# Routing from the transposed input, with rows, statistics and weights taken per expert

### What is the reference?

```python
def _L0_ffn_ref(x, wg, W1, b1, W2, b2):      # x is the layer-normed input
    logits = xf @ wg
    scores = jax.nn.softmax(logits, axis=-1)
    top1 = jnp.argmax(scores, axis=-1)
    combine_w = jnp.take_along_axis(scores, top1[:, None], axis=1)[:, 0]
    rank = ...                               # position among the rows of its expert
    valid = rank < capacity
    ...
    h = jax.nn.gelu(jnp.einsum('ecd,edf->ecf', eb, W1) + b1[:, None, :], approximate=False)
    y = jnp.einsum('ecf,efd->ecd', h, W2) + b2[:, None, :]
    out_flat = jnp.where(valid[:, None], gathered, 0.0) * combine_w[:, None]

x = x + 0.5 * _L0_ffn_ref(_layernorm(x), wg, W1, b1, W2, b2)
x = x + _L0_attn_ref(_layernorm(x), Wq, bq, Wk, bk, Wv, bv, Wo, bo)
x = x + 0.5 * _L0_ffn_ref(_layernorm(x), wg, W1, b1, W2, b2)
```

### What does the change do?

The first layer is routed from `x_t` alone; all 16 transposed blocks get room of their own, and the rows of `x` are no longer loaded there. The gate weights are widened from 10 to 96 columns (`wgw`), of which 8 are used. The margins of the logits to the greatest one go to a small DRAM tensor `lgt`. Experts gather their rows from `x` and the margins from `lgt`. Mean and variance are formed for the gathered rows on VectorE, the power on GpSimd, and the softmax weight with a tanh on ScalarE and five VectorE steps. `x` is copied to `x1` from DRAM to DRAM, and results are scattered there. TensorE gets filler products (`busy`). The second layer's `xg` route stays.

```diff
         def logits_ps(n):
-            return bank[6 + n % 2][:, 0:PG * LW].rearrange("p (t e) -> p t e", t=PG)
+            return bank[6 + n % 2][:, 0:PG * E].rearrange("p (t e) -> p t e", t=PG)
+
+        def logits_wide(u, i):
+            a = (2 * (u % TC) + i) * E
+            return bank[6 + u // TC % 2][:, a:a + WIDE]
...
-            transposed(0)
+                sp.dma_start(xt[u], x_t[bass.ds(u * P, P)].rearrange("p (k n) -> p k n", k=KD)).then_inc(s_xt[u], 16)
+
             sp.dma_start(wgs[:], wg).then_inc(s_wg, 16)
-            for u in range(1, NX):
+            for u in range(U):
                 transposed(u)
...
+            def margins(n):
+
+                t0, w = groups(n)
+                sp.wait_ge(rt_pick, picked(n, 2))
+                sp.dma_start(lgt_rows[:, t0:t0 + w, :], dl0[:, t0:t0 + w, :]).then_inc(s_lg, 16)
+
...
+            weights1(Turn(0, 0, 0))
...
+            for n in range(PN):
+                margins(n)
...
             for ffn in range(2):
-                sp.wait_ge(s_xg, 16 * (PN, PN + NG)[ffn])
+                if ffn == 1:
+                    sp.wait_ge(s_xg, 16 * NG)
                 biases(Turn(ffn, 0, 0))
                 sp.wait_ge(e_xa[0], 16 * GA * (Turn(ffn, 0, 0).n + 1))
+                if ffn == 0:
+                    sp.wait_ge(s_lg, 16 * PN)
+                    sp.dma_start(w2_first, w12[0:P, KD * F:]).then_inc(e_raw2, 16)
                 biases(Turn(ffn, 0, 1))
                 sp.wait_ge(e_xs[0], 16 * (ST - GA) * (Turn(ffn, 0, 0).n + 1))
                 if ffn == 0:
                     weights1(Turn(0, 0, 1))
+                    for c in range(0, C, 2):
+                        part = slice(TC * c, TC * c + 2 * TC)
+                        sp.dma_start(x1_rows[:, part], x_rows[:, part]).then_inc(s_copy, 16)
                     sp.wait_ge(p_lo, 1)
                 weights2(Turn(ffn, 0, 1))
                 with sp.Fori(0, E // 2 - 1) as i:
...
+                width = (D, ROW)[n]
+                g_.indirect_dma_start(out=xs[0:rows, b, j, 0:width], out_offset=None, in_=(x, xg)[n],
                                       in_offset=bass.IndirectOffsetOnAxis(
                                           ap=row_idx[0:rows, e * ST + j:e * ST + j + 1], axis=0),
                                       bounds_check=N - 1, oob_is_err=False).then_inc((e_xa if j < GA else e_xs)[b], 16)
+
+            def gather_margins(e, j):
+
+                rows = P if j < ST - 1 else TAIL
+                g_.indirect_dma_start(out=xs[0:rows, e % 2, j, LOG:MEAN], out_offset=None, in_=lgt,
+                                      in_offset=bass.IndirectOffsetOnAxis(
+                                          ap=row_idx[0:rows, e * ST + j:e * ST + j + 1], axis=0),
+                                      bounds_check=N - 1, oob_is_err=False).then_inc(e_lg[e % 2], 16)
+
+            def slots_rstd(e, gi):
+
+                t0, t1 = GROUPS[gi][2:]
+                pool.wait_ge(e_ve, 2 * e + gi + 1)
+                v = xs[:, e % 2, t0:t1, RSTD]
+                g_.tensor_tensor(v, v, half[:, 0:t1 - t0], ALU.pow).then_inc(e_rs, 1)
 
             def scattered(y):
 
...
+                if ffn == 1:
+                    pool.wait_ge(s_xg, 16 * NG)
                 for e in range(EC):
                     for j in range(ST):
                         gather(ffn, e, j)
+                        if ffn == 0 and (e, j) == (0, SURE - 1):
+                            slots_rstd(0, 0)
+                    if ffn == 0:
+                        if e == 0:
+                            pool.wait_ge(s_lg, 16 * PN)
+                        for j in range(ST):
+                            gather_margins(e, j)
+                            if e == 0 and j == GA:
+                                slots_rstd(0, 1)
+                if ffn == 0:
+                    pool.wait_ge(s_copy, 16 * C // 2)
                 if ffn == 1:
                     pool.wait_ge(s_x2st, 16 * C)
                 first, end = NY * E * ffn, NY * E * (ffn + 1)
                 for y in range(first, end + 2):
                     if y < end:
+                        e, p = y // NY % E, y % NY
+                        if ffn == 0 and p < 2 and e + 1 < E:
+                            slots_rstd(e + 1, p)
                         scatter(ffn, y)
-                        if y // NY % E + EC < E:
-                            gather(ffn, y // NY % E + EC, y % NY)
+                        if e + EC < E:
+                            gather(ffn, e + EC, p)
+                            if ffn == 0:
+                                gather_margins(e + EC, p)
                     if y >= first + 2:
                         scattered(y - 2)
                     if ffn == 0 and y == end - (ST - 2):
                         rstd(a_ve, a_rs, 0, 0, 2)
 
...
-            def row_variance(g, c):
-
-                act.wait_ge(r_mn, g + 1)
-                act.wait_ge(s_x[c], 16)
-                for t in range(TC * c, TC * c + TC):
-                    after(act, r_var, variances(c) + t - TC * c)
-                    s_.activation(junk, xe[:, t, 0:D], ACT.Square, bias=xe[:, t, MEAN:MEAN + 1], scale=-1.0,
-                                  accum_out=xe[:, t, RSTD:RSTD + 1]).then_inc(r_var, 1)
-
...
+            def slots_tanh(x):
+
+                act.wait_ge(e_od, x.g + 1)
+                s_.activation(odds[:], odds[:], ACT.Tanh, scale=0.5).then_inc(e_th, 1)
...
+            def slots_stats(x, gi):
+
+                b, (t0, t1) = x.b, GROUPS[gi][2:]
+                landed(x, gi)
+                for j in range(t0, t1):
+                    v_.bn_stats(stats[:, j - t0, :], xs[:, b, j, 0:D]).then_inc(e_st, 1)
+                dve.wait_ge(e_st, ST * x.g + t1)
+                dve.sem_inc(e_sd, 1)
+                for j in range(t0, t1):
+                    v_.bn_aggr(xs[:, b, j, MEAN:RSTD + 1], stats[:, j - t0, :]).then_inc(e_ag, 1)
+                dve.wait_ge(e_ag, ST * x.g + t1)
+                v = xs[:, b, t0:t1, RSTD]
+                v_.tensor_scalar(v, v, EPS, None, ALU.add).then_inc(e_ve, 1)
+
+            def slots_margins(x):
+
+                dve.wait_ge(e_lg[x.b], 16 * ST * (x.n + 1))
+                dve.wait_ge(e_rs, 2 * x.g + 2)
+                v_.tensor_tensor(odds[:], xs[:, x.b, :, LOG:MEAN],
+                                 xs[:, x.b, :, RSTD].unsqueeze(2).broadcast_to([P, ST, E]), ALU.mult).then_inc(e_od, 1)
+
+            def slots_weights(x):
+
+
+                dve.wait_ge(e_th, x.g + 1)
+                v_.tensor_scalar(odds[:], odds[:], -1.0, 1.0, ALU.mult, ALU.add).then_inc(e_wt, 1)
+                dve.wait_ge(e_wt, 5 * x.g + 1)
+                v_.reciprocal(odds[:], odds[:]).then_inc(e_wt, 1)
+                dve.wait_ge(e_wt, 5 * x.g + 2)
+                v_.tensor_reduce(total_w[:], odds[:], AX.X, ALU.add).then_inc(e_wt, 1)
+                dve.wait_ge(e_wt, 5 * x.g + 3)
+                v_.tensor_scalar(total_w[:], total_w[:], 4.0, -2.0 * E, ALU.mult, ALU.add).then_inc(e_wt, 1)
+                dve.wait_ge(e_wt, 5 * x.g + 4)
+                v_.reciprocal(xs[:, x.b, :, WGT], total_w[:]).then_inc(e_wt, 1)
+
+            def slots_z(x, gi, ffn):
 
                 b, (c0, c1, t0, t1) = x.b, GROUPS[gi]
-                if gi == 0:
-                    dve.wait_ge(e_xa[b], 16 * GA * (x.n + 1))
-                else:
-                    dve.wait_ge(e_xs[b], 16 * (ST - GA) * (x.n + 1))
+                landed(x, gi)
...
+            for w in (wgw, wgc):
+                q = v_.tensor_tensor(w[:, :, 0:E], wgs[:], bank[4][:, 0:E].unsqueeze(1).broadcast_to([P, KD, E]),
+                                     ALU.subtract)
+                q.then_inc(s_wgc, 1)
...
             for g in range(PN):
-                row_means(g)
-                for i in range(PICK - 3):
+                for i in range(CHOOSE):
                     pick(g, i)
                 if g > 0:
-                    add_rows(g - 1)
+                    for i in range(PLACE):
+                        place(g - 1, i)
+                if g > 1:
+                    add_rows(g - 2)
                 for i in range(SLOT):
                     slot(g, i)
-                for c in (2 * g, 2 * g + 1):
-                    if c == C - TWIN:
-                        continue
-                    row_deviation(c)
-                if g == PN - 2:
-                    row_stats(C - TWIN)
-                    w1_lo(Turn(0, 0, 0), 0)
-                pick(g, PICK - 3)
-                place(g, 0)
-                pick(g, PICK - 2)
-                pick(g, PICK - 1)
-                for i in range(1, PLACE):
-                    place(g, i)
+            for i in range(PLACE):
+                place(PN - 1, i)
+            add_rows(PN - 2)
             for ffn in range(2):
                 route_end(ffn)
                 first = Turn(ffn, 0, 0)
                 if ffn == 0:
-                    w1_lo(first, 1)
+                    for k in range(KD):
```

(151 more changed lines are left out.)

63 lines of the change are left out of this document (34 added, 29 removed).

### What does the profiler show before the change?

The page is one execution under the profiler, slowest core; times in us unless marked ns, Lnnn a source line. Parts: engine busy times, 40 slices in busy tenths (PEclk is TensorE's granted clock), DMA queues, the critical chain, the costliest instruction groups (busy, mean ns, idle before and its releaser), DMA issues.

```text
span 660.1 us, 14782 instructions
## 1 busy us (share of the span) xinstructions
PE 606.1 (92%) x4554; PEld 583.1 (88%) x4555; DVE 433.3 (66%) x1100; ACT 418.6 (63%) x943; POOL 275.5 (42%) x279
## 2 busy tenths in 40 slices
PE   7847899999999999978999998689999999999993
PEld 6835899999999999967998897489999999999993
DVE  1565585866767768637788868458575786676841
ACT  1653666767766877636777775287468668576740
POOL 1226324454454761333243422343446465445122
PEclk9997799999999999989999998699999999999997
DMA  9983333325335433137112022332343352433000
GB/s 288 373 324 106 142 98 109 118 101 183 101 103 165 123 114 123 57 90 246 43 56 100 33 100 100 134 118 98 103 162 90 125 174 59 155 113 98 25 19 19
DMA packets 35131, 80.65 MB, mean 122 GB/s; under 512 B 8964, under 2 KB 23436, under 8 KB 29952
## 3 DMA queue, kind: packets, MB, share of 16 engines
q1 hardware_dynamic: 26368, 63.13, 28.9%
q0 software_dynamic: 8704, 16.79, 8.0%
HBM read 61.16 MB, written 23.74 MB: 129 GB/s over the span
## 4 chain that ended last, share of the span: by engine, by line
PE 77%; DVE 8%; ACT 5%; DMA 4%; issue 3%; POOL 1%; DVEq 0%; ACTq 0%; POOLq 0%; SPq 0%
PE bank L1241 23%; PE bank L1242 23%; PE bank L1243 23%; PE bank L1246 4%; ACT shapes L528 2%; DMA xe<-xg,row_idx 1%; DMA xg<-xe 1%; ACT xe L545 1%; PE bank L1256 1%; PE bank L1317 1%; DVE at_lo L844 1%; DMA xg<-xe,row_idx 1%; PE bank L1473 1%; DVE w1l L882 1%; POOL xe L444 0%
## 5 line engine op out<-in xcount | busy, mean ns | idle before, releaser
L545 ACT ACTIVATE xe<-bank,b1s 128x256 f32<-128x256 f32 (+1 forms) x256 | 126.8, 495 | 98.9 <-PE bank L1243 98.3
L917 DVE TENSOR_TENSOR lo_part<-xe,hi_part 128x256 fp32r<-128x256 f32 (+1 forms) x256 | 111.6, 453 | 99.8 <-ACT hi_part L551 99.8
L1241 PE MATMUL bank<-w2h,hi_part 128*128 128x256 f32 (+1 forms) x584 | 165.9, 284 | 0.9 <-DVEq L949 0.9
L1242 PE MATMUL bank<-w2l,hi_part 128*128 128x256 f32 (+1 forms) x584 | 165.1, 283 | 0.0
L1243 PE MATMUL bank<-w2h,lo_part 128*128 128x256 f32 (+1 forms) x584 | 164.6, 282 | 0.0
L1241 PE MATMUL bank<-zth,w1h 128*128 128x256 f32 (+1 forms) x512 | 154.7, 302 | 6.1 <-DVE ztl L908 6.1
L1243 PE MATMUL bank<-zth,w1l 128*128 128x256 f32 (+1 forms) x512 | 153.6, 300 | 0.0
L1242 PE MATMUL bank<-ztl,w1h 128*128 128x256 f32 (+1 forms) x512 | 153.1, 299 | 0.0
L450 POOL DMA_INDIRECT xe<-xg,row_idx x96 | 118.9, 1239 | 41.5 <-issue 28.4
L551 ACT CAST hi_part<-xe 128x256 fp32r<-128x256 f32 (+1 forms) x256 | 110.4, 431 | 12.8 <-ACT xe L545 2.3
L1241 PEld LDWEIGHTS bank<-w2h,hi_part 128*128 128x128 f32 (+1 forms) x584 | 108.8, 186 | 1.9 <-issue 1.1
(11 more groups left out here) (170 smaller groups left out, 1019.3 us busy)
## 6 DMA issues: line engine op xcount, KB each, us to landing
raw<-w SPq DMA_DIRECT2D x31, 1024.0 KB, 5.2
xg<-xe SPq DMA_DIRECT2D x7, 1072.0 KB, 5.1
arena<-x_t SPq DMA_DIRECT2D x16, 256.0 KB, 4.2
xe<-x SPq DMA_DIRECT2D x8, 512.0 KB, 6.0
out<-xe SPq DMA_DIRECT2D x8, 512.0 KB, 2.9
xe<-xg SPq DMA_DIRECT2D x7, 512.0 KB, 6.8
xe<-b SPq DMA_DIRECT2D x16, 128.0 KB, 3.1
xe<-xg,row_idx POOLq DMA_INDIRECT x96, 3.8
```

The costliest lines, as they stand in the source:

```text
L545: s_.activation(h, bank[2 + i % 4][:, 0:c1 - c0], ACT.Gelu, bias=b1s[:, x.b, f:f + 1]).then_inc(e_g, 1)
L917: v_.tensor_tensor(hl[:, f, c0:c1], hbuf[:, i % NH, 0:c1 - c0], hh[:, f, c0:c1].bitcast(F32), ALU.subtract).then_inc(e_hl, 1)
L1241: t_.matmul(o, ah, bh, start=first, stop=False)
L1242: t_.matmul(o, ah, bl, start=False, stop=False)
```

### What were the times without the change?

| what | value |
|---|---|
| time, median of 3 runs (lowest, highest) | 659.54 us (658.10, 660.37) |
| the profiled execution's own time, its span | 661.85 us, 660.1 us |
| busy share PE, DVE, ACT, POOL | 92%, 66%, 63%, 42% |
| bytes moved by DMA | 80.65 MB |
| ScalarE squares, L528, before 62 us | x28, 14.2 us, 508 ns each |
| gate product, L1256 | x128, 28.3 us |
| statistics of one tile on VectorE, L753 | 411 ns each |
| issue of a gather on GpSimd, L450 | x96, 1239 ns each |

### Did it help?

The kernel now needs 4.3% more time.

The changed kernel took 687.41 us (median of 4 runs, 686.75 to 690.44) against 659.95 us for the kernel before: a ratio of 1.043, 95% interval 1.039 to 1.047. It is 27.5 us slower, where 17 us faster was forecast.

What follows compares the result with a forecast made beforehand. First-layer routing was taken to bound the first 62 us, TensorE the rest. 659.5 us less 20 at the start plus 3 allowed gave 642.5 us, range 634 to 654; faster 0.88, same 0.04, slower 0.08.

Steps and rivals of the forecast that it cites:

- The start gains 20 us: Before the first expert product: routing without the x load and row write-out starts that product near 42 us, not 62.2.
- most of it should hide: First expert loop: added VectorE (3.5 us) and GpSimd (6 us) work per expert mostly hides while TensorE is busy all 30.
- 3 us allowed for the loop: Allowance of 3 us in all, named after the partly hidden loop work, x copy ahead of second w2, and late first w2.
- five more gathers: First expert loop, GpSimd: five added gathers per expert, about 6 us, beside 14.3 of 30 us busy before.
- VectorE's added work of 3.5 us per expert: First expert loop: statistics and five weight steps add about 3.5 us of VectorE per expert, mostly hidden.
- The strongest way to slower: Expert loop: statistics wait for GpSimd's queued power, TensorE idles 3 us on eight experts, w2 delayed: 665 us; slower 0.08.
- The table reloads in that rival: Expert loop, part of the 665 us case: ScalarE reloads tables around each tanh; no separate size; slower 0.08.
- The copy of `x` and the late w2: DRAM copy of x queues ahead of second expert's w2, first's w2 is prepared late; within the 3 us allowed in all.

### Why was the prediction wrong?

The main cause of the slowdown, 687.4 us against 660.0, is GpSimd's in-order queue in the first expert loop. The change put eight more steps in it for every expert: six gathers of margins and two powers, one of which TensorE's next rows wait for. With the power formed on VectorE instead and nothing else changed the kernel took 662.3 us, with the margin gathers left out instead 664.2 us, and with both gone 656.9 us. In the traces the loop from the first product to the attention is 225.8 us before, 269.5 after and 237.2 with both gone: 32.3 of the 43.7 us that the loop lost. Of the other 11.4 us, 11.1 are the statistics and weight steps of the gathered rows, nearly all on VectorE: with those left out as well the loop took 226.1 us and the kernel 642.6 us.

Point by point:

- **The start gains 20 us: right.** Forecast was the first product at 42 us instead of 62.2; it came at 41.7. The sum's terms held: the gate product was to be done by 22 us (its last instruction starts at 21.2; it stepped at 116 ns, 109 were counted), the last group's choice of expert was to come at 24 (24.2), the row indices at 30.5 (29.3), the norming at 39 (38.7).
- **The step that failed: "most of it should hide", with 3 us allowed for the loop.** The loop lost 43.7 us. It was argued from busy shares: VectorE 20.4, GpSimd 14.3 of 30 us. For GpSimd the count was too low and the reading was wrong. The count: five more gathers were priced at 6 us per expert. The change adds six (`int(N / E * 1.25) + 1` is a capacity of 641 rows, so six tiles per expert, not 513 rows and five) and two powers, and GpSimd was busy 23.4 us per expert after it, against 14.0 before. That a stretch of 30 us has 20.5 us busy, near the 14.3 + 6 of the forecast, is luck: the turn had grown to 33 us. Each of the 18 transfers also has about 0.3 us of issue that is not counted as busy, and one gather per expert took 3.2 to 3.6 us (median of all: 1.03). So the queue was occupied 29 us per expert, where the loop before did one in 28.2. The reading: before the change nothing in the loop that TensorE needed soon came from GpSimd's arithmetic; after it, a power of 0.75 us stood behind those transfers, and TensorE waited up to 6.8 us each time, 28.5 us in seven waits.
- **VectorE's added work of 3.5 us per expert: size too low, and not hidden.** Its rows, with GpSimd's parts gone, are 10.7 (statistics) + 3.1 (aggregates) + 8.9 (margins and weights, six small groups, and the two EPS steps) = 22.7 us for five experts, 4.5 each. With ScalarE's tanh it made the loop 11.1 us longer although VectorE was busy only 21.4 of 30 us in one stretch of it. In that kernel TensorE waited 6.4 us for low parts and 4.6 us for normed rows of VectorE, 11.0 in all, where before the change it waited 0.2 us for both: steps were placed ahead of those that TensorE wants.
- **The strongest way to slower was named, at 665 us:** the norming of the rows held up by the power behind scatters and gathers, TensorE idle 3 us per expert. The mechanism is what happened; its price was half of it, 22.5 us over the forecast where the kernel was 44.9 over. The idle time itself was near, 24 us forecast and 28.5 us in seven waits of up to 6.8; left out were VectorE's share (11.1 us) and restarts at a lower clock, whose part no run separates. The chance of 0.08 was far too low for a dependence that could be read off the program: a wait of TensorE's chain on the queue that issues every transfer.
- **The table reloads in that rival did not occur.** Between 60 and 310 us the trace after has one table load of ScalarE, at the start of the attention, as the trace before has. By the Trainium skill (ScalarE: Activation LUTs, "Table sets: the hidden batching unit") tanh is listed in the sets of exp and of sigmoid, gelu is the anchor of another set, and functions of different sets cost a load each; here tanh stands between gelus with none, so the measurement decides.
- **The copy of `x` and the late w2: about nothing, as far as the runs show.** With all else removed, ScalarE waited 5.9 us once for the second expert's weights, and the whole loop was 0.3 us longer than before.
- Moving the power two triplets of transfers (scatter, gather of rows, gather of margins) earlier in the queue, which looks like the repair, made it 712.5 us: GpSimd then stood up to 6.7 us waiting for VectorE's variance, with gathers behind that VectorE in turn needed. This change of order did not repair the full queue; no run has another order.

What remains of the balance: behind the loop the kernel after is 2.3 us longer (374.4 against 372.1). No run isolates this; the other five kernels with the change have 373.2 to 374.9 there.

### What carries over to other kernels?

Before giving a small operation to the engine that issues the indirect transfers, count what the queue holds per turn, issue gaps included, and look at what stands ahead of the operation at the moment when it becomes ready. Here a busy share of 48% of a stretch left out the gaps: the queue held 16.4 us of 27.8 per turn before the change, and 29 of 33 after it. A side engine with a third of its time free can still lengthen a loop bound by another engine when new steps are put ahead of those that the bound engine waits for; a gain in the prologue, got once, is easily paid back by a cost that comes once per expert.

### What did the runs show of the hardware?

- The fp32 gate product with 10 moving columns stepped at 219 ns, with 96 columns, and filler products ahead of it, at 116 ns. The record of the granted clock shows 1.00 for the first 10 us of both kernels, so it does not tell the two apart; whether the columns or the fillers did it was not separated.
- After a wait of 6.8 us TensorE restarted at half pace. The products of 256 columns follow each other at 0.21 us in the timeline below, and the granted clock from 73 to 76 us is 0.50, the level of 1.2 GHz; from 140.2 us on, behind a wait of 3.45 us and at a granted clock of 1.00, they step at 0.12 us. The granted clock averages 0.94 in each of the four stretches of 30 us from 150 to 270 us, where it was 1.00 before the change.

```profile
73.07 1.12 PE L1318 MATMUL bank<-ident,xe 128*128 128x128 f32 x4 [6.83 <-DVE xe L958]
...
74.19 0.42 PE L1314 MATMUL bank<-w2l,hi_part 128*128 128x256 f32 x1
74.41 0.41 PE L1315 MATMUL bank<-w2h,lo_part 128*128 128x256 f32 x1
```

- One gather per expert took 3.2 to 3.6 us instead of 1.0, at the same place of the turn, five times between 75 and 240 us (before: twice between 60 and 250 us). GpSimd's and VectorE's timelines of the kernel after:

```profile
149.69 3.22 POOL L463 DMA_INDIRECT xe<-x,row_idx  x1 [0.31 <-issue]
```

```profile
149.40 1.20 DVE L904 TENSOR_TENSOR w2l<-raw,w2h 128x1024 fp32r<-128x1024 f32 x1
150.53 1.08 DVE L974 TENSOR_TENSOR lo_part<-xe,hi_part 128x256 fp32r<-128x256 f32 x3
```

In the first 1.9 us of this gather VectorE works through two-input subtractions without a pause. The Trainium skill (GPSIMD Engine Reference, "Key points") says that GpSimd shares its SBUF interfaces with VectorE and contends with instructions that have two SBUF inputs; the rows agree with that, but no run here isolates it.
